# Merged phase: later up steps after attention, two down tiles either side of the heads, and a separate output for the second half

## Chip, cores and metric

The kernel runs on one core of one Trainium2 chip. The metric is the device time of one launch in microseconds; the lower the better. It is a single program with TensorE (PE), VectorE (DVE), ScalarE (ACT), GpSimd (POOL) and SyncE (SP), in f32 nearly throughout. SP issues all DMAs.

## What is computed

Eight sequences of 1024 tokens with 256 features go through four residual blocks, each normalised before and after:

```python
# per sequence, x is (1024, 256)
attention over the 16 heads of each token: Q, K, V = x @ W.T + b, scores = Q_q . K_k / 4, softmax, then @ Wo.T + bo
mixture of 16 experts (4 of them per token, chosen by group) plus a shared expert
bidirectional state-space block: conv, silu, a scan over 1024 steps with 16 states, out_w, proj_w
feed-forward "BitLinear": h = relu(x @ w_fc.T ...) ** 2 (1024 wide), y = h @ w_proj.T
```

In the notation of the kernel, a block's close is layer norm of its output, residual add into `xt`, and layer norm of that for the next block (`ln_stats`, `ln_rstd`, `ln_apply`, `add_residual`). The weights of the BitLinear block are made ternary and merged with a low-rank term once, ahead of everything.

## The kernel before

After a set-up phase and a phase with the attention of sequence 0, the program has one phase for each sequence `seq` (the loop at the end of `build`). Such a phase holds the experts, then the state-space block in 8 units of 16 states, and then a **merged stage**: the feed-forward block of `seq` together with the attention of `seq + 1` (flag `then`, true for seven of the eight). All engines meet in a barrier at the end of the phase.

A sequence is 8 tiles of 128 tokens (`NT`), in two halves of 4 tiles (`CT`). Each engine has its order written out by hand, and they meet only through semaphores. In the merged stage the order is:

- **PE**, rounds i = 0 to 7: `scores(i)` (24 matmuls recorded), transposes and projections for tile i + 2, and in between the feed-forward's `up(s)` steps (two per token half and 128 hidden features; 16 in all, numbers 8 to 15 for the second half) and `bit_down(n)` tiles (8 matmuls each; n = 0 to 3 for the first half, tokens 512 to 1023, 4 to 7 for the second half). `UP_AT`, `DOWN_AT` and `XN_AT` say in which round which of them stand; `XN_AT` is the transposition of the second half's normalised input, which all of ups 8 to 15 need. Then `heads()`: for every tile a transpose of the attention output (`heads_t`) and the projection with Wo. Then `pe_close`: 8 transposes for the next phase.
- **DVE**: `products(i + 1)`, `maxima(i)`, `outputs(i - 1)` in each round, 4 us a large operation; then the feed-forward's close `f_close`, then `dve_close`, which evacuates `heads()` (`out_proj`, L774) and closes the attention block.
- **POOL**: `pre_add` (L799, part of the sum for the scores) and `probs` (L542, probabilities times values), the `rstd` steps and the residual adds (L473).
- **ACT**: exponentials, evacuations, `relu` and `square` (L1924, L1933), the copies of the down tiles (`bit_out`, L1937), `norm_close` (L1815), and in `act_close` the copies of the heads (L699) and of the last transposes (L492).
- **SP**: `store_heads(i)` writes each tile's attention output to DRAM (L569), `load_heads` reads it back in another layout as `An` (L578), `x_store` writes the finished half of `seq` (L1188), `load_moe` loads the expert weights of the next phase (L584, L585).

The down tiles of both halves are evacuated into `ytok`, and the feed-forward result of both halves is added into `xt` and stored from there. So `dve_close`, which writes `ytok` and (with POOL) `xt` for the next sequence, waits for all feed-forward adds (`f_added`), and POOL's attention adds wait for both output stores (`x_out`). The weights `WpT` of the down tiles are at 16 KB, in the way of `wuT`, so `load_moe` comes after the down tiles.

## Time and profile before

| | us |
|---|---|
| median of 3 timed runs (6636.35 to 6637.27) | 6636.92 |
| the profiled execution, its own time | 6625.42 |
| its span | 6623.6 |
| PE busy | 5575.1 (84%) |
| DVE busy | 5277.5 (80%) |
| POOL busy | 4311.5 (65%) |
| ACT busy | 3180.0 (48%) |

The rows further down come from the profiled execution, which is 11.5 us shorter than the median of the timed runs. Times in them count from the start of the span. In a timeline a row is a run of like instructions: start, length, engine, line, operation, output and inputs, count, and in brackets the idle time ahead of it with what ended it. The first merged stage lies at 884 to 1044 us of the span; the other six have the same shape.

### The profile page before, as it was taken

The numbers are of one execution on the slowest core, as the hardware profiler recorded it, in microseconds if no ns is written. First come the engines' busy times: TensorE is split into PE (matmuls) and PEld (weight loads), VectorE is DVE, ScalarE is ACT, GpSimd is POOL, SyncE is SP. The second block draws the span as 40 slices with busy tenths as digits, with TensorE's granted clock in tenths as the row PEclk, the third lists the DMA queues.
The fourth block names the chain that finished last, engine by engine and source line by source line (L and its number), as shares of the span: only waits on it lengthen the run. The fifth ranks groups of instructions, "written<-read, shape, count | busy, mean of one in ns | idle before, by whom it ended". The sixth has DMA issues, their size and how long they took to land. (4 is left out here: it accounts for less than half of the span.)

```text
span 6623.6 us, 57737 instructions
## 1 busy us (share of the span) xinstructions
PE 5575.1 (84%) x17964; PEld 3176.4 (48%) x17964; DVE 5277.5 (80%) x5936; ACT 3180.0 (48%) x6694; POOL 4311.5 (65%) x2638
## 2 busy tenths in 40 slices
PE   5788898787988879888789887898878888888887
PEld 3444455443644436444365444554445544454444
DVE  5579975799758997499974999659987599865995
ACT  1156631576316762166522675227742377424673
POOL 3269861699617886188761996629965399644984
PEclk8899999999999999999999999999999999999998
DMA  2101111111111111011120111101111011110110
GB/s 79 46 33 48 39 36 51 36 49 48 25 49 42 46 52 45 29 42 46 51 56 13 45 49 51 55 10 49 46 49 54 14 52 45 43 47 20 49 49 29
DMA packets 252055, 284.57 MB, mean 43 GB/s; under 512 B 144954, under 2 KB 209378, under 8 KB 245860
## 3 DMA queue, kind: packets, MB, share of 16 engines
q1 hardware_dynamic: 251748, 280.88, 13.2%
q8 instruction: 143, 2.34, 0.1%
q14 instruction: 164, 1.34, 0.1%
HBM read 259.76 MB, written 21.07 MB: 42 GB/s over the span
## 5 line engine op out<-in xcount | busy, mean ns | idle before, releaser
L2082 POOL TENSOR_TENSOR wk<-wk 128x1024 f32<-128x1024 f32 x1024 | 2381.4, 2360 | 23.0 <-DVE wk L1383 14.2
L1373 DVE TENSOR_TENSOR_SCAN wk<-ps,wk 128x1024 f32<-128x1024 f32 x1024 | 2315.6, 2281 | 91.4 <-ACT ps L1910 58.8
L1594 PE MATMUL ps<-wk,ident 128*128 128x512 f32 x4096 | 2029.5, 623 | 24.1 <-DVE wk L1393 24.1
L1910 ACT ACTIVATE ps<-wk,Aneg 128x255 f32<-128x255 f32 x4096 | 1702.0, 462 | 702.3 <-DVE wk L1373 690.9
L1594 PEld LDWEIGHTS ps<-wk,ident 128*128 128x128 f32 x4096 | 750.6, 200 | 653.4 <-issue 612.7
L1383 DVE TENSOR_TENSOR wk<-wk,ps 128x1024 f32<-128x1024 f32 x800 | 959.7, 1200 | 11.0 <-issue 10.9
L438 POOL TENSOR_SCALAR rstd<-mv 128x4 f32<-128x4 f32 x128 | 30.6, 239 | 1056.6 <-DVE mv L430 1055.5
L1589 PE MATMUL ps<-wk,sel 112*128 112x256 bf16 x800 | 230.6, 288 | 497.1 <-DVE wk L1383 488.9
L1537 PE MATMUL ps<-xnp,inT 128*128 128x256 f32 (+1 forms) x2048 | 559.6, 399 | 85.1 <-ACT wk L1780 62.7
L542 POOL TENSOR_TENSOR wk<-wk 128x4096 f32<-128x4096 f32 x64 | 530.7, 8294 | 59.9 <-ACT wk L693 59.9
L1537 PEld LDWEIGHTS ps<-xnp,inT 128*128 128x128 f32 x2048 | 395.5, 198 | 329.9 <-issue 117.2
L2010 POOL TENSOR_TENSOR wk<-wk 128x1024 f32<-128x1024 f32 x224 | 521.0, 2360 | 3.2
L1228 DVE TENSOR_TENSOR wk<-wk,ps 128x512 f32<-128x512 f32 x192 | 131.8, 687 | 435.0 <-PE ps L1640 434.2
L1589 PEld LDWEIGHTS ps<-wk,sel 112*128 112x128 bf16 x800 | 77.9, 97 | 821.8 <-DVE wk L1383 780.7
L1356 DVE SCALAR_TENSOR_TENSOR wk<-ps,convw,wk 128x256 f32<-128x256 f32 x768 | 369.5, 483 | 62.5 <-ACT wk L1822 43.0
L1634 PE MATMUL ps<-xnp,wk 128*128 128x512 f32 x768 | 395.4, 639 | 21.1 <-PEq L71 21.1
L1640 PE MATMUL ps<-xnp,wk 128*128 128x512 f32 x768 | 374.5, 610 | 0.0
L1878 ACT ACTIVATE wk<-ps 128x512 f32<-128x512 f32 x192 | 114.6, 597 | 522.8 <-PE ps L1634 522.8
L631 PE MATMUL ps<-wk,ident 128*128 128x256 f32 x1536 | 357.4, 390 | 4.4 <-DVE wk L738 3.3
L1500 PE MATMUL ps<-wk 128*128 128x256 f32 x1536 | 346.1, 382 | 0.0
L799 POOL TENSOR_TENSOR wk<-wk 128x1024 f32<-128x1024 f32 x64 | 152.2, 2379 | 294.2 <-DVE wk L722 294.2
L722 DVE TENSOR_TENSOR wk<-wk,ps 128x4096 f32<-128x4096 f32 x64 | 282.5, 4415 | 70.5 <-ACT wk L680 70.5
(192 smaller groups left out, 7361.9 us busy)
## 6 DMA issues: line engine op xcount, KB each, us to landing
wk<-bc_scr SPq DMA_DIRECT2D x312, 512.0 KB, 3.6
wk<-in_wgT SPq DMA_DIRECT2D x8, 1536.0 KB, 7.7
wk<-in_wuT SPq DMA_DIRECT2D x8, 1536.0 KB, 10.8
wk<-in_wdn SPq DMA_DIRECT2D x8, 1536.0 KB, 6.9
wk<-in_x SPq DMA_DIRECT2D x16, 512.0 KB, 8.1
wk<-in_x SPq DMA_DIRECT2D x8, 1024.0 KB, 5.7
o_scr<-wk SPq DMA_DIRECT2D x64, 128.0 KB, 3.0
wk<-o_scr SPq DMA_DIRECT2D x32, 256.0 KB, 3.5
```

Source lines behind the costliest of these rows:

```text
L542: return engine.tensor_tensor(prodO[i % 2][:, heads], Es[i % 2][:, heads].rearrange("p q (a k) -> p q a k", a=1).broadcast_to([P, n, D, H] ...
L631: mm = nc.tensor.matmul(s_slot(), ident[:], prodS[i % 2][:, d, :], start=(d == order[0]), stop=(d == order[-1]))
L1356: V.scalar_tensor_tensor(out=o, in0=x[:, s:s + MC], scalar=convw[:, d, e, TAPS - 1 - j:TAPS - j], in1=o, op0=ALU.mult, op1=ALU.add)\
L1373: V.tensor_tensor_scan(h, in_time(d, flat(decay(m))), h, 0.0, ALU.mult, ALU.add).then_inc(scanned, 1)
L1383: V.tensor_tensor(hc[w % RC], hb[m % DS], col(c_row()).broadcast_to([P, NDI, MC]), ALU.mult)\
L1537: mm = nc.tensor.matmul(o, inT[:, d, k, row:row + P], xnp[:, k, x0:x0 + (XW if kind == X else MC)], start=(k == 0), stop=(k == KC - 1))
L1594: mm = nc.tensor.matmul(bank(j), ident[:], h[:, 2 * j:2 * j + 2, :] .rearrange("p e t -> p (e t)"), start=first, stop=last)
L1634: mm = nc.tensor.matmul(bank(s % 2), wgT[:, k, j * P:(j + 1) * P], xnT[:, k, c * CH:(c + 1) * CH], start=(k == 0), stop=(k == KC - 1))
L1640: mm = nc.tensor.matmul(bank(2 + s % 2), wuT[:, k, j * P:(j + 1) * P], xnT[:, k, c * CH:(c + 1) * CH], start=(k == 0), stop=(k == KC - 1))
L1910: nc.scalar.activation(decay(m)[:, e, rest(d)], dl[g % 2][:, e, rest(d)], ACT.Exp, scale=Aneg[:, d, e, n:n + 1]).then_inc(dA_done, 1)
L2010: nc.gpsimd.tensor_tensor(hb[n], hb[n], col(Bb[j % 2][:, i, :]).broadcast_to([P, NDI, MC]), ALU.mult).then_inc(pw, 1)
L2082: nc.gpsimd.tensor_tensor(hb[n], du[g % 2], col(Bb[j % 2][:, n % NB, :]) .broadcast_to([P, NDI, MC]), ALU.mult).then_inc(dbu, 1)
```

## The change

- Loop order: down tiles 0 to 3 stand one per round in rounds 3 to 6. The second half's transposes and all of ups 8 to 15 stand in round 7.
- After the loop PE does down tiles 4 and 5, the heads, down tiles 6 and 7, and then the last transposes. ACT follows that order; `act_heads` is split off from `act_close`. Down tiles 5 and 7 use PSUM bank 7, which holds the softmax reciprocals, so PE waits for all attention outputs ahead of tile 5 (`outputs_made`).
- The second half's feed-forward output goes to a buffer of its own (`fy`), with statistics of its own (`fst`, `fmv`, `frstd`), and its residual is a copy (`fx`), made by a DMA from `xt` to `fx` inside the chip (`x_keep`). It is normalised by DVE and added by POOL as their last steps in the phase, and stored from `fy`. That store's semaphore `f_stored` lives outside the phases and is waited for in the next phase, ahead of the load of `wdn` and of the next inputs.
- The first half's close leaves the loop: DVE takes its statistics after the last attention output, POOL and ACT follow behind the loop.
- `dve_close` waits only for the first half's adds, ahead of `out_proj(1)`; POOL waits for the first half's store only ahead of its second attention add, and for `fx` ahead of the first.
- Buffers move: `An` to 64 KB, `WpT` to 24 KB (its load now also waits for all projections of the state-space block, `out_mm`), `xnr` and `vs` to 16 KB. `load_moe` now waits for all up steps and stands behind the first half's store.

The diff, cut to its core:

```diff
+        f_stored = ctx.enter_context(nc.semaphore("f_stored"))
...
-        xnr = [area((24 + i) * KB, KC, P) for i in range(2)]
-        vs = [area((26 + i) * KB, D, H) for i in range(2)]
+        xnr = [area((16 + i) * KB, KC, P) for i in range(2)]
+        vs = [area((18 + i) * KB, D, H) for i in range(2)]
...
-        An = area(24 * KB, NT, C)
+        An = area(64 * KB, NT, C)
...
         mbias = [area(at_bias + i * (NT // NCH), NT // NCH) for i in range(2)]
-        nbias = mbias + [area(11 * KB + KB // 2 + i * (NT // NCH), NT // NCH) for i in range(3)]
+        nbias = mbias + [area(128 * KB + i * (NT // NCH), NT // NCH) for i in range(3)]
+        fy, fx = [area((120 + 4 * i) * KB, NT // NCH, C) for i in range(2)]
+        fst, fmv, frstd = [area(128 * KB + KB // 4 + n, NT, w) for n, w in ((0, 6), (NT * 6, 2), (NT * 8, 1))]
+        frstd = frstd.rearrange("p i a -> p (i a)")
...
         WfT = area(0, KC, HF)
-        WpT = area(16 * KB, NF, C)
+        WpT = area(24 * KB, NF, C)
...
-        OWN, NEXT = (st, mv, rstd), (xst, xmv, xrstd)
+        OWN, NEXT, LAST = (st, mv, rstd), (xst, xmv, xrstd), (fst, fmv, frstd)
...
-                return transposed, project_qk, project_v, scores, heads, pe_close
+                def outputs_made():
+                    pe.wait_ge(o_made, NT)
+
...
 
-                def act_close():
+                def act_heads():
 
                     for i in range(NT):
                         act.wait_ge(an_t, i + 1)
                         nc.scalar.copy(AnT[:, :, i * P:(i + 1) * P],
                                        bank(i % 4)[:, 0:C].rearrange("p (k t) -> p k t", k=KC)).then_inc(ant_ev, 1)
+
+                def act_close():
                     xn_scalar(act, cs, 0, 0, (0, 2))
 
-                return x_evac, spread_q, spread_v, exps, act_close
+                return x_evac, spread_q, spread_v, exps, act_heads, act_close
...
 
-                def dve_close():
+                def dve_close(f_added=None):
 
                     out_proj(0)
                     ln_stats(dve, cs, ytok, 0, 0, wo_ev)
+                    if f_added:
+                        dve.wait_ge(f_added, CT)
                     out_proj(1)
...
                     pool.wait_ge(raw_in, 16)
-                    if x_out:
-                        pool.wait_ge(x_out, 16 * NCH)
                     add_residual(pool, cs, 0, 0, x_raw)
                     ln_rstd(pool, cs, 1, 1)
                     ln_rstd(pool, cs, 0, 2)
+                    if x_out:
+                        pool.wait_ge(x_out, 16)
...
             NB0 = 2
-            UP_AT = {0: (2, 3), 1: (4, 5), 2: (6, 7), 5: (8, 9, 10), 6: (11, 12, 13), 7: (14, 15)}
-            DOWN_AT = {3: (0, 1), 4: (2, 3), 7: (4, 5, 6, 7)}
-            XN_AT = 5
+            UP_AT = {0: (2, 3), 1: (4, 5), 2: (6, 7), 7: tuple(range(NF, 2 * NF))}
+            DOWN_AT = {3: (0,), 4: (1,), 5: (2,), 6: (3,)}
+            XN_AT = 7
...
+                    return bank(6 - n % 2 if n < CT else 6 + n % 2)[:, 0:C]
 
...
                     sp.dma_start(sel[0:PARTS * NE, :, :], sel_scr).then_inc(sel_in, 16)
+                    if seq:
+                        sp.wait_ge(f_stored, 16 * seq)
                     sp.dma_start(wdn, a["wdn"]).then_inc(wdn_in, 16)
                     if then:
...
                     sp.wait_ge(dA_done, NDI * DS * NU)
+                    sp.wait_ge(out_mm, NU)
                     sp.dma_start(WpT, wp_scr).then_inc(wp_in, 16)
                     if then:
                         sp.wait_ge(sig, weighed(NU - 1))
                         sp_load_raw(sp, (seq + 1) * NT)
 
-                    def x_store(n):
-
-                        c = 1 - n
-                        sp.wait_ge(f_added, CT * (n + 1))
-                        sp.dma_start(out.rearrange("s (i p) c -> (s i) p c", p=P)
-                                     [seq * NT + c * CT:seq * NT + (c + 1) * CT, :, :]
-                                     .rearrange("i p c -> p i c"), xt[:, c * CT:(c + 1) * CT, :]).then_inc(x_out, 16)
+                    rows_out = out.rearrange("s (i p) c -> (s i) p c", p=P)
+
+                    def x_keep():
+                        sp.wait_ge(m_added, NT)
+                        sp.dma_start(fx, xt[:, 0:CT, :]).then_inc(fx_in, 16)
+
+                    def x_store_first():
+                        sp.wait_ge(f_added, CT)
+                        sp.dma_start(rows_out[seq * NT + CT:(seq + 1) * NT, :, :].rearrange("i p c -> p i c"),
+                                     xt[:, CT:, :]).then_inc(x_out, 16)
+
+                    def x_store_last():
+                        sp.wait_ge(f_added, 2 * CT)
+                        sp.dma_start(rows_out[seq * NT:seq * NT + CT, :, :].rearrange("i p c -> p i c"),
+                                     fy).then_inc(f_stored, 16)
 
                     if then:
-                        store_heads, load_heads, load_moe = sp_heads(sp)
-                        for i in range(NT):
+                        x_transposed, store_heads, load_heads, load_moe = sp_heads(sp)
+                        for i in range(NT - 2):
                             store_heads(i)
-                        x_store(0)
+                        x_transposed()
+                        x_keep()
+                        for i in range(NT - 2, NT):
+                            store_heads(i)
                         load_heads()
-                        x_store(1)
+                        x_store_first()
+                        sp.wait_ge(h_mm, 2 * NF)
                         load_moe()
                         sp.wait_ge(wt_in, 64)
                     else:
-                        x_store(0)
-                        x_store(1)
+                        x_keep()
+                        x_store_first()
+                    x_store_last()
+                    sp.wait_ge(fx_in, 16)
                     sp.wait_ge(wf_in, 16)
                     sp.wait_ge(wp_in, 16)
-                    sp.wait_ge(x_out, 16 * NCH)
+                    sp.wait_ge(x_out, 16)
+                    if not then:
+                        sp.wait_ge(f_stored, 16 * NSEQ)
 
...
 
-                        c = 1 - n
-                        if what == "stats":
-                            ln_stats(dve, fcs, ytok, c, n, f_ev, n * CT)
+                        if n == 0:
+                            ln_stats(dve, fcs, ytok, 1, 0, f_ev, 0)
+                        elif what == "stats":
+                            ln_stats(dve, fcs, fy, 0, 1, f_ev, CT, to=LAST)
                         else:
-                            ln_apply(dve, fcs, ytok, c, n)
+                            ln_apply(dve, fcs, fy, 0, 1, fy, to=LAST)
 
                     if then:
...
                             close_step(0, CLOSE_LAST[i], 3, 1)
-                        if i == 5:
-                            f_close(0, "stats")
                     if then:
                         outputs(NT - 1)
+                    f_close(0, "stats")
+                    if then:
+                        dve_close(f_added)
                     f_close(1, "stats")
                     f_close(1, "apply")
-                    if then:
-                        dve.wait_ge(f_added, NT)
-                        dve_close()
 
                 @block.tensor
...
                             pe.wait_ge(wp_in, 16)
+                        if then and n == CT + 1:
+                            outputs_made()
...
                             project_v(i + 2)
+                    bit_down(CT)
+                    bit_down(CT + 1)
                     if then:
                         heads()
+                    bit_down(CT + 2)
+                    bit_down(CT + 3)
+                    if then:
                         pe_close()
 
...
                         act.wait_ge(f_mm, n + 1)
-                        nc.scalar.copy(ytok[:, FTILES[n], :], f_slot(n)).then_inc(f_ev, 1)
+                        nc.scalar.copy(ytok[:, FTILES[n], :] if n < CT else fy[:, n - CT, :], f_slot(n)).then_inc(f_ev, 1)
...
                             norm_close(mcs, ytok if NORM_LAST[i] == 1 else xt, 0, 2 + NORM_LAST[i] - 1)
-                        if i == 6:
-                            norm_close(fcs, ytok, 1, 4)
+                    norm_close(fcs, ytok, 1, 4)
+                    bit_out(CT)
+                    bit_out(CT + 1)
+                    if then:
+                        act_heads()
+                    bit_out(CT + 2)
+                    bit_out(CT + 3)
                     if then:
                         act_close()
...
                                 norm_bias(mcs, 0, 3 + level, 2 + level - 1)
-                        if i == 5:
-                            ln_rstd(pool, fcs, 1, 0)
-                            norm_bias(fcs, 1, 0, 4)
-                        if i == 6:
-                            add_residual(pool, fcs, 1, 0)
-                    ln_rstd(pool, fcs, 0, 1)
-                    add_residual(pool, fcs, 0, 1)
+                    ln_rstd(pool, fcs, 1, 0)
+                    norm_bias(fcs, 1, 0, 4)
+                    add_residual(pool, fcs, 1, 0)
+                    pool.wait_ge(fx_in, 16)
                     if then:
                         pool_close(x_out)
+                    ln_rstd(pool, fcs, 0, 1, to=LAST)
+                    for i in range(CT):
+                        pool.wait_ge(fcs[4], CT + i + 1)
+                        nc.gpsimd.tensor_tensor(fy[:, i, :], fx[:, i, :], fy[:, i, :], ALU.add).then_inc(f_added, 1)
```

## Rows read from the trace of the kernel before

**Rows 1.** The page, part 1: busy time, share of span, instructions.

```profile
PE 5575.1 (84%) x17964; PEld 3176.4 (48%) x17964; DVE 5277.5 (80%) x5936; ACT 3180.0 (48%) x6694; POOL 4311.5 (65%) x2638
```

**Rows 2.** SP's timeline in the drain: start us, us until last issue, line, count.

```profile
1015.73 1.93 SPq L578 DMA_DIRECT2D wk<-o_scr  x4
1023.20 0.38 SPq L1188 DMA_DIRECT2D out_x<-xt  x1
```

**Rows 3.** The page, part 6: DMA issues, KB each, median us to landing.

```profile
out_x<-xt SPq DMA_DIRECT2D x16, 512.0 KB, 3.5
```

**Rows 4.** PE's timeline: first merged stage, start of next phase, last down tiles.

```profile
921.69 5.45 PE L631 MATMUL ps<-wk,ident 128*128 128x256 f32 x24
...
934.03 5.45 PE L631 MATMUL ps<-wk,ident 128*128 128x256 f32 x24
...
973.35 5.42 PE L1690 MATMUL ps<-xnp,wk 128*128 128x512 f32 x12 [1.17 <-ACT xnp L492]
...
1002.94 14.08 PE L1704 MATMUL ps<-wk 128*128 128x256 f32 x64 [1.72 <-ACT wk L1933]
1018.57 1.05 PE L641 MATMUL ps<-ident,wk 128*128 128x128 f32 x6 [1.54 <-DMA wk<-o_scr]
...
1023.78 1.10 PE L657 MATMUL ps<-wk 128*128 128x256 f32 x4 [1.91 <-DVE ytok L774]
...
1038.66 2.89 PE L483 MATMUL ps<-ident,ytok 128*128 128x128 f32 x8 [8.23 <-DVE ytok L449]
1044.22 3.75 PE L1634 MATMUL ps<-xnp,wk 128*128 128x512 f32 x4 [2.67 <-PEq L71]
1047.77 3.15 PE L1640 MATMUL ps<-xnp,wk 128*128 128x512 f32 x4
1050.75 1.04 PE L483 MATMUL ps<-ident,ytok 128*128 128x128 f32 x8
...
6598.76 14.08 PE L1704 MATMUL ps<-wk 128*128 128x256 f32 x64 [2.25 <-ACT wk L1933]
```

**Rows 5.** DVE's timeline, first merged stage: a loop round, then the drain.

```profile
927.17 0.42 DVE L733 TENSOR_REDUCE mx<-ps 128x16 f32<-128x256 f32 x1 [1.78 <-PE ps L631]
...
1003.97 3.16 DVE L542 TENSOR_TENSOR wk<-wk 128x2048 f32<-128x2048 f32 x1
...
1012.25 0.42 DVE L768 TENSOR_TENSOR wk<-wk,ps 128x256 f32<-128x256 f32 x1
...
1019.71 2.20 DVE L449 TENSOR_SCALAR ytok<-ytok,mv,rstd 128x256 f32<-128x256 f32 x4 [1.54 <-POOL rstd L440]
1023.21 0.76 DVE L774 TENSOR_TENSOR ytok<-ps,bo 128x256 f32<-128x256 f32 x2 [1.29 <-POOL xt L473]
...
1030.82 2.18 DVE L449 TENSOR_SCALAR ytok<-ytok,mv,rstd 128x256 f32<-128x256 f32 x4
...
1036.14 1.38 DVE L449 TENSOR_SCALAR ytok<-ytok,mv,rstd 128x256 f32<-128x256 f32 x4
1037.87 2.93 DVE L449 TENSOR_SCALAR ytok<-xt,mv,rstd 128x256 f32<-128x256 f32 x4 [0.35 <-POOL rstd L440]
```

**Rows 6.** POOL's timeline, first merged stage.

```profile
941.92 2.35 POOL L799 TENSOR_TENSOR wk<-wk 128x1024 f32<-128x1024 f32 x1
944.24 8.81 POOL L542 TENSOR_TENSOR wk<-wk 128x4096 f32<-128x4096 f32 x1
...
1020.20 2.97 POOL L473 TENSOR_TENSOR xt<-xt,ytok 128x256 f32<-128x256 f32 x4 [0.60 <-DVE ytok L449]
```

**Rows 7.** ACT's timeline: end of the first merged stage, and the last sequence.

```profile
1041.59 1.07 ACT L492 COPY xnp<-ps 128x512 f32<-128x512 f32 x2 [13.91 <-PE ps L483]
...
6594.13 2.06 ACT L1815 ACTIVATE ytok<-ytok,wk,rstd 128x256 f32<-128x256 f32 x4
```

**Rows 8.** Stretches: busy us (count) per engine, PEclk granted, DMA share, GB/s.

```profile
1038.00:1042.00 4.00, 2.76 (x8) 1.16 (x8) 2.81 (x4) 0.41 (x1) 2.65 (x4) 0.50 0.00 0
...
1048.00:1051.00 3.00, 3.00 (x7) 1.17 (x7) 0.84 (x3) 0.60 (x1) 0.00 (x0) 0.62 0.92 365
```

More of the change, by code:

```diff
@@ L589, in load_moe, with x_transposed @@
                     sp.wait_ge(raw_in, 16)
-                return store_heads, load_heads, load_moe
+                def x_transposed():
+                    sp.wait_ge(x_mm, NT)
+                return x_transposed, store_heads, load_heads, load_moe
             def pe_att(pe):
@@ L662, in pe_close @@
                     xn_tensor(pe, cs, 0, 2, (0, 2))
-                return transposed, project_qk, project_v, scores, heads, pe_close
+                def outputs_made():
+                    pe.wait_ge(o_made, NT)
+                return transposed, project_qk, project_v, scores, outputs_made, heads, pe_close
             def act_att(act):
@@ L834, in _ @@
                 sp.wait_ge(brow_in, 16)
-                store_heads, load_heads, load_moe = sp_heads(sp)
+                _, store_heads, load_heads, load_moe = sp_heads(sp)
                 for i in range(NT):
@@ L842, in _ @@
             def _(pe):
-                transposed, project_qk, project_v, scores, heads, pe_close = pe_att(pe)
+                transposed, project_qk, project_v, scores, outputs_made, heads, pe_close = pe_att(pe)
                 transposed(0)
@@ L862, in _ @@
             def _(act):
-                x_evac, spread_q, spread_v, exps, act_close = act_att(act)
+                x_evac, spread_q, spread_v, exps, act_heads, act_close = act_att(act)
                 x_evac(0)
@@ L1008, in build @@
                 "cm sig gated out_mm out_ev xn_mm xn_ev xe_mm xe_ev xe_nb c_part kept pw psig",
-                "sel_in wt_in nb_made h_mm relu_done sq_done f_mm f_ev x_out",
+                "sel_in wt_in fx_in nb_made h_mm relu_done sq_done f_mm f_ev x_out",
             )
@@ L1024, in build @@
                  cm, sig, gated, out_mm, out_ev, xn_mm, xn_ev, xe_mm, xe_ev, xe_nb, c_part, kept, pw, psig) = ms_
-                (sel_in, wt_in, nb_made, h_mm, relu_done, sq_done, f_mm, f_ev, x_out) = fs_
+                (sel_in, wt_in, fx_in, nb_made, h_mm, relu_done, sq_done, f_mm, f_ev, x_out) = fs_
                 e_added, e_xn_ready = ecs[5], ecs[7]
@@ L1117, in f_slot @@
                 def f_slot(n):
-                    return bank(6 - n % 2)[:, 0:C]
+                    return bank(6 - n % 2 if n < CT else 6 + n % 2)[:, 0:C]
                 def evacuated(piece):
@@ L1707, in _ @@
                     if then:
-                        transposed, project_qk, project_v, scores, heads, pe_close = pe_att(pe)
+                        transposed, project_qk, project_v, scores, outputs_made, heads, pe_close = pe_att(pe)
                     pe.wait_ge(e_ev, NT)
@@ L1936, in bit_out @@
                         act.wait_ge(f_mm, n + 1)
-                        nc.scalar.copy(ytok[:, FTILES[n], :], f_slot(n)).then_inc(f_ev, 1)
+                        nc.scalar.copy(ytok[:, FTILES[n], :] if n < CT else fy[:, n - CT, :], f_slot(n)).then_inc(f_ev, 1)
                     if then:
-                        x_evac, spread_q, spread_v, exps, act_close = act_att(act)
+                        x_evac, spread_q, spread_v, exps, act_heads, act_close = act_att(act)
                         x_evac(0)
@@ L1966, in _ @@
                             norm_close(mcs, ytok if NORM_LAST[i] == 1 else xt, 0, 2 + NORM_LAST[i] - 1)
-                        if i == 6:
-                            norm_close(fcs, ytok, 1, 4)
+                    norm_close(fcs, ytok, 1, 4)
+                    bit_out(CT)
+                    bit_out(CT + 1)
+                    if then:
+                        act_heads()
+                    bit_out(CT + 2)
+                    bit_out(CT + 3)
                     if then:
```

1 line of the change is left out of this document (removed).

## The prediction

> **What bounds the kernel now.** I read the page's busy times first [rows 1]: TensorE is busy 84% and VectorE 80% of the span, so neither alone is the bound, and the question belongs to one stage. The change touches the drain of the merged phase, which runs seven times (sequences 0 to 6, one period about 809 us), and in a simpler form once for the last sequence. The DMA-issue timeline of SP [rows 2] gives its frame in the first instance: the transposed reload of the heads, An, is issued at 1015.73 us, the second output store at 1023.20. The next phase starts at 1044.22, where TensorE issues again [rows 4].
>
> TensorE's timeline [rows 4] shows two regimes. Up to the last up step it is almost without gaps: it is the bound there. A round with two up steps lasts 934.03 - 921.69 = 12.34 us; one with two down tiles 3.45 us more, since four tiles take 14.08 with their tail and a tile, less overlap, 3.45. Then four down tiles run from 1002.94, heads start at 1018.57 after 1.54 us of waiting for the An load, and stall again 1.91 us on VectorE. After heads TensorE is idle 8.23 us, does 8 transposes, and idles again. VectorE's timeline [rows 5] says why: the last attention output is ready only at 1012.67; VectorE then serves the feed-forward close (normalisation at 1019.71, GpSimd's residual adds ending 1023.17 [rows 6]) before it takes the first output projection at 1023.21. The attention close then is one serial chain, from 1030.82 to 1040.80 on VectorE, and ScalarE's copies of the transposes end at 1042.66 [rows 7]. The barrier adds 1.5 us.
>
> **The change part by part.**
> 1. *Loop order.* Down tiles 0 to 3 go one per round in rounds 3 to 6, and all eight later up steps into round 7. TensorE's total is the same: what leaves rounds 3 and 4 comes back behind the scores of round 7. So I leave the start of down tile 4 at 1002.9. What moves is attention. Rounds 3 to 6 drop to a round of 12.3 us or less. Can the other engines follow? GpSimd needs 2.35 + 8.81 = 11.16 us a round [rows 6]; VectorE was idle 1.78 us in the 12.34 us round [rows 5], so it needs about 10.6. Walking the waits forward: scores 4 starts at 946.4, scores 5 at 958.7, scores 6 at 971.0, scores 7 (no projection in round 6) at 979.75, which is just when GpSimd's pre-add 7 ends (979.65); scores 7 ends at 985.05. GpSimd's product 6 then ends at 988.45, VectorE sums it by 993.5, and round 7's own part (1003.97 to 1012.67, 8.7 us [rows 5]) ends at 1002.15. So the last attention output comes 10.5 us earlier than 1012.67.
> 2. *Up steps at round 7.* The transposes, ScalarE's copies with 1.17 us of idle [rows 4], and eight ups of 1.72 us (a third of the 5.42 us of three, less overlap) run from 985.05 to 1001.0; rectify and squares until 1002.9. This agrees with point 1. Cost 0.
> 3. *Heads between the down tiles.* An is ready 1018.57 - 1012.67 = 5.9 us after the last output, so at 1008.1. Heads start after two down tiles: 1002.94 + 2 x 3.45 = 1009.85. Slack 1.8 us; the 1.54 us wait goes. ScalarE's evacuation of tile 5 precedes its head copies: +0.2. The new wait of down tile 5 for all attention outputs (its bank holds the softmax reciprocals) is met 4.2 us ahead; behind it all TensorE would queue.
> 4. *The VectorE stall goes.* Before, the third projection started at 1023.78 and the chain's head at 1030.82: 7.04 us. Unstalled, the third projection starts 3.1 us after heads begin. So the chain's head is at 1009.85 + 0.2 + 3.1 + 7.04 = 1020.2, 10.6 us earlier. VectorE's new wait for the first half's residual is met: stats at 1002.2, GpSimd 1.9, ScalarE's apply 2.06 [rows 7] behind the squares, adds until 1009.4, against its need at 1017. Down tiles 6 and 7 (6.9 us) run under the chain, until about 1026.6.
> 5. *The attention close* keeps its length, 1040.80 - 1030.82 = 9.98 us: VectorE ends it at 1030.2. GpSimd's wait for the first output store (landing 3.5 us after issue [rows 3], issued at 1009.6) is met ten us ahead.
> 6. *The second half's close is new behind it.* Its four statistics and aggregates 1.75 us; GpSimd's rstd 0.08 + 1.35; apply and adds 1023.17 - 1019.71 = 3.46 us [rows 5, 6]. Sum 6.65: GpSimd ends at 1036.9. SP then issues the store: 0.4 us for the issue [rows 2], 0.2 for the waits behind it, so 1037.5. It is no longer waited for inside the phase. Barrier 1.5: next start 1039.05. TensorE's last transposes and ScalarE's copies (to about 1032) are covered.
> 7. *Costs taken at nothing.* The 512 KB residual copy inside the chip: the nearest row is 3.5 us for an output store of equal size [rows 3]; it is issued near 983, and the next store on SP's queue waits for an output until 993. WpT's load waits for the last projection (about 891) and is used at 939. The raw input queued behind it is used after 1020. The expert weights are now issued about 1010 instead of 1023.6, and covered. The next phase's wait for the store (3.5 us) delays only loads used well into its expert stage. Without cover each would cost at most its landing time.
> 8. *The last sequence.* ScalarE's 2.06 us apply between rectify 13 and 14 [rows 7] moves behind the squares. TensorE did not stop for it; its wait ahead of the down tiles was 2.25 us there against 1.72 in the merged phases [rows 4]: 0.5 us gained.
>
> **Sum.** 1044.2 - 1039.05 = 5.15 us a phase, seven times 36.0, plus 0.5: 36.5 us. On the profiled execution 6625.4 - 36.5 = 6588.9; the median of the three timed runs is 11.5 us above that execution, so 6636.9 - 36.5 = 6600.4. Bounds of what no row shows: SP as the last engine into the barrier costs 0 to 1.6 us; ScalarE's interleaving 0 to 0.5. That makes 4.1 to 5.9 a phase: 6595 to 6608. I take 5.15, since the issue row and the barrier row are both direct.
>
> **A rule weighed.** VectorE's four applies last 2.93 us beside GpSimd's adds and 1.38 without them [rows 5]. The Trainium skill, "SBUF — State Buffer", section "Who interferes with whom", says that the two share a port pair which one instruction holds whole; the rows agree, and by that rule, too, the new close is slow for the same reason. The sum already uses the contended 3.46.
>
> **Rivals.**
> *A, the next phase starts on a worse clock.* The granted clock was 0.50 of full in the last transposes, after 8.23 us of idle, and still 0.62 in the stretch 4 to 7 us into the next phase [rows 8]. Before, transposes came 5.6 us ahead of the phase start; now they end 8 us ahead and idle follows. If the full clock (2.4 instead of 1.2 GHz) comes later, the first transposes of the expert stage, on its chain, slip by 0.6 to 0.8 (a second group of matmuls at 3.75 instead of 3.15) and are 1.85 longer (2.89 against 1.04) [rows 4]: 2.6 us, so 18 us in all: 6619. The idle lengths (8.2 and 8) are nearly equal, which speaks for no change. The Trainium skill, "TensorE: Matmul & The Clock Gate", section "What's actually happening", says that recent activity releases a throttled default; by it, either side is open.
> *B, it starts warmer.* At full clock from the start the transposes come up to 1.9 us earlier (VectorE's apply allows no more): 13 us, 6587.
> *C, the attention loop does not catch up.* Rounds with one down tile have GpSimd at 11.16 of 12.3 us, and scores 7 meets its pre-add with 0.1 us to spare. Each us of slip beyond the 1.8 us of slack delays heads by one. A slip of 4 us gives 3 a phase: 6615.
> *D, slower: An still lands late.* The mechanism is rival C in full: the last output stays at 1012.67, heads start at 1018.57, the chain's head is at 1028.7 (only the VectorE stall gone), its end 1038.7, and the second half's close of 6.65 + 0.6 us, which before lay ahead of it, now follows: 1046.0 instead of 1042.66. That is 3.3 us lost a phase, 23 in all: 6660. It turns from gain to loss where heads start after 1015.0, an output later than 1009.1, an advance below 3.6 us. The 12.34 us round with two ups, an equal load, speaks against it.
> *E, the change does not do what it says,* as a queue on SP (the copy, the new wait ahead of the expert weights) takes the gain: no change, 6637.
>
> **How the numbers follow.** Forecast 0.60, A 0.11, B 0.09, C 0.10, D 0.07, E 0.03. The range from 6586 to 6620 takes in forecast, A, most of B and of C: about 0.85. 0.2% is 13.3 us, about what a measurement of this kernel can tell; faster than 6623.7 holds forecast, A, B and most of C, 0.86; within 0.2% 0.06 (E, part of C); slower 0.08.
>
> **What would show it.** Right: in the first merged phase the last head store at 1002.5 (not 1013), first head transpose at 1009.9 without a wait on the An load, down tiles 6 and 7 at full clock between heads and the last transposes, GpSimd's last adds ending near 1037, the next phase at 1039. Wrong: VectorE or TensorE idle behind GpSimd's products in rounds 5 to 7 (C, D); the expert stage's transposes later than 6.5 us after the phase start, where 1050.75 - 1044.22 is 6.5 (A); SP's last store far from GpSimd's last add (E).

## The result and the profile after

The changed kernel takes 6598.94 us (median of 5, 6596.87 to 6603.84), against 6636.35 for the kernel before on the same chip: ratio 0.9948, 95% interval 0.9934 to 0.9962. A second set of timed runs (`after_again` below) gave 6597.86 against 6632.87: 0.9950, 0.9936 to 0.9963. That is 37 and 35 us; the forecast was 36.5 us and 6600.4. The profiled execution took 6598.75 us, its span 6597.0.

SP's timeline of the first merged stage after, to be held against [rows 2]: start, length until the last issue, engine, line, copy, count.

```profile
925.45 62.10 SPq L573 DMA_DIRECT2D o_scr<-wk  x6
987.66 0.94 SPq L1206 DMA_DIRECT2D wk<-xt  x1
996.41 8.10 SPq L573 DMA_DIRECT2D o_scr<-wk  x2
1007.16 1.91 SPq L582 DMA_DIRECT2D wk<-o_scr  x4
...
1041.14 0.39 SPq L1215 DMA_DIRECT2D out_x<-wk  x1
1043.34 0.32 SPq L1147 DMA_DIRECT2D wk<-sel_scr  x1
```

The stage begins some 4 us later than in the first trace, for reasons that lie before it (below), so times are best counted from its own marks. **The drain stretch**, from the issue of the first head store to the next phase's first load, is 1043.34 - 925.45 = 117.89 us. In the kernel before it is:

```profile
921.09 91.96 SPq L569 DMA_DIRECT2D o_scr<-wk  x8
...
1044.19 0.33 SPq L1132 DMA_DIRECT2D wk<-sel_scr  x1
```

1044.19 - 921.09 = 123.10. So the stretch is 5.21 us shorter. It repeats: 123.1 in six of the seven phases before (one 123.5), 117.9 in six of the seven after (one 118.3). TensorE (PE) after, the answers to [rows 4]:

```profile
991.58 14.01 PE L1723 MATMUL ps<-xnp,wk 128*128 128x512 f32 x32 [1.17 <-ACT xnp L496]
1007.31 7.17 PE L1739 MATMUL ps<-wk 128*128 128x256 f32 x32 [1.72 <-ACT wk L1973]
1014.32 0.82 PE L648 MATMUL ps<-ident,wk 128*128 128x128 f32 x6
...
1022.11 1.97 PE L664 MATMUL ps<-wk 128*128 128x256 f32 x8 [0.34 <-DVE ytok L786]
1023.91 7.07 PE L1739 MATMUL ps<-wk 128*128 128x256 f32 x32
1032.31 0.44 PE L487 MATMUL ps<-ident,ytok 128*128 128x128 f32 x2 [1.33 <-DVE ytok L453]
...
1043.37 3.75 PE L1667 MATMUL ps<-xnp,wk 128*128 128x512 f32 x4 [8.42 <-PEq L71]
...
1049.70 1.04 PE L487 MATMUL ps<-ident,ytok 128*128 128x128 f32 x8
```

All eight ups are one run, two down tiles follow, and the first head transpose has no bracket: An does not stop it. VectorE's stall inside the heads is down from 1.91 to 0.34 us. The other two tiles fill the time in which TensorE stood idle for 8.23 us, and its idle time is now at the very end. VectorE, then GpSimd and ScalarE after, answering to [rows 5 to 7]:

```profile
996.30 2.29 DVE L546 TENSOR_TENSOR wk<-wk 128x2048 f32<-128x2048 f32 x1
...
1003.70 0.42 DVE L780 TENSOR_TENSOR wk<-wk,ps 128x256 f32<-128x256 f32 x1
...
1024.45 2.19 DVE L453 TENSOR_SCALAR ytok<-ytok,mv,rstd 128x256 f32<-128x256 f32 x4
...
1031.52 2.94 DVE L453 TENSOR_SCALAR ytok<-xt,mv,rstd 128x256 f32<-128x256 f32 x4 [0.36 <-POOL rstd L444]
...
1037.60 2.19 DVE L453 TENSOR_SCALAR wk<-wk 128x256 f32<-128x256 f32 x4 [1.55 <-POOL wk L444]
```

```profile
1038.09 2.96 POOL L2172 TENSOR_TENSOR wk<-wk 128x256 f32<-128x256 f32 x4 [0.60 <-DVE wk L453]
```

```profile
1034.99 1.07 ACT L496 COPY xnp<-ps 128x512 f32<-128x512 f32 x2 [3.60 <-PE ps L487]
```

Counted from the start of down tile 4 (1007.31; so the last output, at 1003.70 + 0.42, stands at -3.19, and ScalarE's last copies end at 1034.99 + 1.07, which is 28.75), the prediction's steps in this stage stand so:

| us after down tile 4 begins | before | predicted | after |
|---|---|---|---|
| last attention output ready | 9.73 | -0.8 | -3.19 |
| heads start on PE | 15.63 | 6.9 | 7.01 |
| VectorE begins the attention close | 27.88 | 17.3 | 17.14 |
| VectorE ends it | 37.86 | 27.3 | 27.15 |
| GpSimd's last add ends | 37.71 | 34.0 | 33.74 |
| ScalarE's last copies end | 39.72 | about 29 | 28.75 |
| next phase begins on PE | 41.28 | 36.1 | 36.06 |

### The profile page after: what moved, and what is told of

The parts are those of the page before. It is cut to its first block and busy times, and to the rows that moved or that the text cites. A ratio compares the mean times of both kernels' runs of the same rounds, so it can differ in the third digit from the quotient of the medians.

```text
span 6597.0 us, 57790 instructions
## 1 busy us (share of the span) xinstructions
PE 5575.0 (85%) x17964; PEld 3184.5 (48%) x17964; DVE 5270.5 (80%) x5936; ACT 3180.3 (48%) x6694; POOL 4313.5 (65%) x2638
## 5 line engine op out<-in xcount | busy, mean ns | idle before, releaser
L1862 ACT ACTIVATE wk<-ps,convb,convw 128x256 f32<-128x256 f32 x224 | 126.5, 565 | 443.7 <-PE ps L1570 443.7
```

## Experiments

Every run was timed beside the kernel before on its own chip; the medians of that kernel lie between 6628 and 6636 us, so runs on different chips are compared by their ratios. "Stretch" is the drain stretch as defined above, given for all seven phases.

**after_again: the changed kernel once more.** No edit.

> The changed kernel once more, to see what repeats. Theory (the drain is the whole gain): the stretch from the first head store to the next phase's first load is 117.9 us in all seven merged phases, as in the first profile (123.1 before, so 5.2 us a phase), and any difference between executions lies in other stretches, where single stretches are 1.7 us longer with a granted clock below 1.00. Rival (part of the gain is lost to something that the change does at the start of the state-space stage): the stretch between the first two stores to bc_scr is again 52.55 us in most sequences and never 50.87 in all. Time 6597 to 6604.

Measured: 6597.86 us; stretches 117.9 in four phases, 118.3 in one and 117.1 in two. The two are short because their first head store was issued later: counted from down tile 4, the next phase began after 36.0 us in them too. The stretch between the first two stores to `bc_scr`, the first unit of the state-space stage, was 50.85 us in two phases and 52.55 in six. The first trace of the changed kernel has two and six as well; the kernel before has 50.87 in all eight. So the sign by which the rival was to be known did come. Work and order there are the same. The stretches view of the changed kernel, 12 us that begin 6.9 us ahead of the first of the two stores, once in sequence 2 and once in sequence 1 (columns as in [rows 8]):

```profile
1981.90:1993.90 12.00, 11.26 (x46) 8.92 (x45) 1.32 (x3) 5.98 (x10) 1.74 (x3) 0.88 0.21 70
1178.00:1190.00 12.00, 11.26 (x52) 9.21 (x51) 1.29 (x3) 6.01 (x10) 1.73 (x3) 1.00 0.18 57
```

The same 24 recorded matmuls of a down tile of the experts, in that order:

```profile
1186.76 5.45 PE L1533 MATMUL ps<-wk 128*128 128x256 f32 x24
```

```profile
1990.69 7.13 PE L1533 MATMUL ps<-wk 128*128 128x256 f32 x24
```

The granted clock was 0.88 against 1.00, and the matmuls 1.68 us longer: the difference of the two stretches. This is outside the drain, and it varies from phase to phase.

**before_again: the kernel before once more.** No edit.

> The kernel before once more, with its trace. Theory (executions differ only in stretches of lower granted clock outside the drain): the stretch from the first head store to the next phase is 123.1 us in all seven phases; the time is 6628 to 6637 us, and single unit stretches of the state-space stage may be 1.7 us longer or shorter than in the first trace. Rival (the kernel before has no such stretches of low clock, so the change brings them): every phase has 50.87 us between its first two stores to bc_scr.

Measured: 6632.62 us, against 6634.59 for the same kernel's other runs (0.9995, 0.9986 to 1.0004). The drain stretch was 123.1 in five phases, 122.3 and 122.7 in the other two (from down tile 4: 41.3 and 41.6 us, as in the first trace). The rival came out half: the first unit was again 50.87 us in all eight, but others were 1.6 to 2 us longer than in the first trace (expert stage 143.8 against 141.6, later units 58.04 against 56.38 and 63.29 against 61.64), and single phases took 806.5 to 812.8 us where they were 808.5 to 809.5 before. So low-clock stretches come in both kernels, in different places. That is why two single traces can differ by 26.6 us (spans 6623.6 and 6597.0) where the medians differ by 37: the seven drain stretches sum to 862.1 and 825.6, 36.5 less, the last sequence is 1.9 shorter (below), and the rest of the span gave some 12 back, six first units of 1.7 among it. Between the two later traces the spans differ by 34.8 (6631.5 and 6596.7) and the stretches by 36.6, so there all the rest comes to some 2.

**order_undone: loop order of before.**

```diff
-            UP_AT = {0: (2, 3), 1: (4, 5), 2: (6, 7), 7: tuple(range(NF, 2 * NF))}
-            DOWN_AT = {3: (0,), 4: (1,), 5: (2,), 6: (3,)}
-            XN_AT = 7
+            UP_AT = {0: (2, 3), 1: (4, 5), 2: (6, 7), 5: (8, 9, 10), 6: (11, 12, 13), 7: (14, 15)}
+            DOWN_AT = {3: (0, 1), 4: (2, 3)}
+            XN_AT = 5
```

> The changed kernel with the loop order of before (down tiles 0, 1 in round 3 and 2, 3 in round 4; ups 8 to 15 in rounds 5 to 7), all else as changed. Theory (the order in the loop is what brings the last attention output 10.5 us earlier, and without it the second half's close is 6.65 us of new work at the end): PE stops ahead of down tile 5 until the last output, heads start about 15.6 us after down tile 4 begins (7.0 in the changed kernel), stretch from first head store to next phase 126.6 us instead of 123.1 before, 6661 us in all: slower than before. Rival (the separate output and the heads between the down tiles carry the gain by themselves): 118 to 121 us a stretch, 6600 to 6620.

Measured: 6670.18 us against 6632.87, ratio 1.0059 (1.0045 to 1.0072); stretches 125.5 to 126.9. PE's timeline of this kernel:

```profile
1002.14 3.72 PE L1739 MATMUL ps<-wk 128*128 128x256 f32 x16 [1.72 <-ACT wk L1973]
1011.09 5.80 PE L1739 MATMUL ps<-wk 128*128 128x256 f32 x16 [5.23 <-issue]
1016.78 1.06 PE L648 MATMUL ps<-ident,wk 128*128 128x128 f32 x6
```

Down tile 5 stands 5.23 us in front of the wait for the last output, which comes at 1010.98; heads start 14.6 us after tile 4 begins (expected 15.6). This is rival D of the prediction, and its mechanism is shown: with the late output, the whole rest of the change is a loss of 2.8 us a phase, because the second half's close now follows the attention close. Seven times 2.8 is 19.5 of the 37 us by which the run is slower. The other 18 lie outside the stretch: single first units and phase starts are 1.7 to 2 us longer in its trace, as in the others, and the rest I did not follow. The time is 9 us above the 6661 expected; its profiled execution took 6663.69.

**heads_last: all four tiles ahead of the heads.**

```diff
-                    bit_down(CT)
-                    bit_down(CT + 1)
-                    if then:
-                        heads()
-                    bit_down(CT + 2)
-                    bit_down(CT + 3)
+                    for n in range(CT, 2 * CT):
+                        bit_down(n)
+                    if then:
+                        heads()
```

(and the same on ScalarE with `bit_out` and `act_heads`)

> The changed kernel with all four down tiles ahead of the heads on PE and ScalarE; order of the loop and separate output stay. Theory (heads between the tiles hides two tiles, 6.9 us, under the attention close): heads start 13.8 us after down tile 4 begins, stretch 117.9 + 6.9 = 124.8 us, 6599 + 48 = 6647 us, slower than before by 0.16%. Rival (An was the bound, so the place of the heads is worth only the 1.5 us of its wait): about 119.5 us, 6610.

Measured: 6647.46 us against 6632.87, 1.0023 (1.0013 to 1.0032); stretches 124.8 in six phases and 125.2 in one. Exactly two tiles are lost.

```profile
1005.67 14.08 PE L1739 MATMUL ps<-wk 128*128 128x256 f32 x64 [1.72 <-ACT wk L1971]
1019.59 0.82 PE L648 MATMUL ps<-ident,wk 128*128 128x128 f32 x6
```

An is there; the heads start 13.9 us after tile 4, when the tiles let them. With the second half's close at the end, an early output alone gains nothing: the stretch is 1.7 us longer than before.

**heads_last_close_first: the second half's close ahead of the attention close.** On top of heads_last, on VectorE (and likewise on GpSimd):

```diff
-                    if then:
-                        dve_close(f_added)
                     f_close(1, "stats")
                     f_close(1, "apply")
+                    if then:
+                        dve_close(f_added)
```

> As heads_last, and VectorE and GpSimd close the second half of the feed-forward block ahead of the attention close, as in the kernel before (its own output buffer stays). What is left of the change is the loop order and the buffer. Theory (VectorE's wait for GpSimd's adds, 1.3 us, is all that the buffer saves in that place): stretch 121.8 us, 6627 us. Rival (the earlier attention outputs shorten the drain by themselves): below 119 us, under 6610.

Measured: 6633.30 us against 6632.87, 1.0002 (0.9993 to 1.0011); stretches 121.8 in three phases, 123.2 to 123.5 in four. In the first merged stage the close takes VectorE's time just as in the kernel before; only the wait for GpSimd's adds is gone, and the projections follow without a bracket:

```profile
1024.92 2.20 DVE L453 TENSOR_SCALAR wk<-wk 128x256 f32<-128x256 f32 x4 [1.61 <-POOL wk L444]
1027.04 0.74 DVE L786 TENSOR_TENSOR ytok<-ps,bo 128x256 f32<-128x256 f32 x2
```

Loop order and buffer without the interleaved heads: no measurable gain. The time is 6 us above the 6627 expected. In part that is the four longer phases, and the granted clock tells them from the other three. In the 4 us that begin 6.9 us after the heads start it was 1.00 in the three phases of 121.8, and 0.57 or 0.72 in the four of 123.2 to 123.5. The second merged stage:

```profile
1838.00:1842.00 4.00, 4.00 (x16) 3.14 (x14) 2.49 (x11) 0.75 (x2) 0.14 (x1) 0.57 0.39 131
```

**filler: PE busy up to the barrier and beyond.**

```diff
                         pe_close()
+                        for _ in range(14):
+                            nc.tensor.matmul(bank(1), ident[:], r2[:, 0, :], start=True, stop=True)
```

> The changed kernel with 14 matmuls of 512 columns (about 6.0 us at full clock) on PE behind the last transposes of a merged phase, whose results nobody reads. They fill the idle time up to the barrier. Theory A/B of the prediction (the clock at the start of the next phase is set by what PE did just before, and is on the path there): granted clock 1.00 in the first 3 us of the next phase instead of 0.50, the transposes of the expert stage up to 1.9 us earlier, stretch from phase start to first bc_scr store 140 instead of 142 us, 13 us in all: 6586. Rival (the clock there is not on the path, or is low again anyway): 6599, no change.

Measured: 6650.12 us against 6634.59, 1.0023 (1.0014 to 1.0033). My size was wrong: 14 took 12.18 us, twice what I had put down, since one such f32 matmul is two recorded ones; they ended after everything else and the stretch became some 124.5 in most phases (122.99 the shortest). But the run still answers its question. PE at the start of the next phase:

```profile
1035.77 12.18 PE L1806 MATMUL ps<-wk,ident 128*128 128x512 f32 x28
1049.48 1.96 PE L1667 MATMUL ps<-xnp,wk 128*128 128x512 f32 x4 [1.53 <-PEq L71]
...
1053.18 1.41 PE L487 MATMUL ps<-ident,ytok 128*128 128x128 f32 x8
1055.76 6.01 PE L1660 MATMUL ps<-rwT,xnp 128*128 128x16 f32 x32 [1.16 <-ACT xnp L496]
```

and the granted clock in two stretches there:

```profile
1049.40:1052.40 3.00, 2.92 (x7) 1.43 (x8) 1.69 (x8) 1.88 (x2) 1.06 (x2) 1.00 0.64 149
1058.00:1061.00 3.00, 3.00 (x16) 3.00 (x16) 0.00 (x0) 0.00 (x0) 0.00 (x0) 0.50 0.19 58
```

At full clock (2.4 GHz) the transposes came 3.7 us into the phase instead of 6.3. In the next group, 32 small matmuls, the granted clock then fell to the half (1.2 GHz), and the group took 6.01 instead of 3.75 us. The start was at 1.00 in all seven phases. From phase start to first `bc_scr` store it was 144.2 us in the phase shown here, 140.9 in the next and 141.9 in the other five, against 141.5 to 142.1 in six phases of the changed kernel and 145.0 in one. So the better clock was given back, which is the answer to rival B. Rival A's condition, a worse clock than before, did not come about in the traces of the changed kernel.

**filler_short: six of them.** `range(14)` becomes `range(6)`.

> The changed kernel with 6 matmuls of 512 columns behind PE's last transposes, results unread. In the run with 14 they took 12.18 us, ran 6.6 us past the others' end and lengthened the stretch to 124.5 us; PE then was at full clock at the start of the next phase, yet the expert stage did not get shorter. Six take 5.2 us and end before the barrier. Theory (a better clock in the first 5 us of the phase is given back in the next stretches of low clock there, so rivals A and B of the prediction have no price): stretch 117.9, from phase start to first bc_scr store 142 us (141.9 to 144 as without), 6595 to 6603. Rival B of the prediction: 140 us there, 6586.

Measured: 6601.67 us against 6628.12, 0.9957 (0.9942 to 0.9972); stretches 117.9, and 141.5 to 143.8 to the first `bc_scr` store. In the first merged stage the fillers took 5.32 us and left 3.28 us of idle before the phase, and its first matmuls took 3.75 us, as without them. In the later stages they took 6.5 to 6.6 us and left some 1.8 us of idle (2.1 in one), and in five of the seven phases the start was at full clock. The first of these five, and then the same place in the changed kernel:

```profile
1849.75 1.96 PE L1667 MATMUL ps<-xnp,wk 128*128 128x512 f32 x4 [1.84 <-PEq L71]
...
1853.44 1.41 PE L487 MATMUL ps<-ident,ytok 128*128 128x128 f32 x8
1856.02 5.71 PE L1660 MATMUL ps<-rwT,xnp 128*128 128x16 f32 x32 [1.17 <-ACT xnp L496]
```

```profile
1852.56 1.03 PE L487 MATMUL ps<-ident,ytok 128*128 128x128 f32 x8
1854.76 4.07 PE L1660 MATMUL ps<-rwT,xnp 128*128 128x16 f32 x32 [1.17 <-ACT xnp L496]
```

The phases begin at 1849.71 and 1846.90. So the transposes come 3.7 us into the phase instead of 5.7, and the group behind them ends after 12.0 us instead of 11.9. Its granted clock:

```profile
1850.00:1853.00 3.00, 3.00 (x8) 1.14 (x7) 1.45 (x9) 1.59 (x2) 1.26 (x2) 1.00 0.63 157
1859.00:1862.00 3.00, 3.00 (x14) 3.00 (x15) 0.00 (x0) 0.24 (x1) 0.00 (x0) 0.50 0.03 10
```

In all five it was 142.0 us to the first `bc_scr` store. The stretch was not made longer here, so this run shows the theory without the flaw of the longer one: the gain that rival B put on a full clock at the start was nil.

**deferred: the second half's close in the next phase.** The main edits on VectorE, GpSimd and SP (the same steps leave the merged stage, and the counts of `f_added` and its like move by one close, `F0`):

```diff
+                    if seq:
+                        ln_stats(dve, fcs, fy, 0, 0, to=LAST)
                     shared(1)
+                    if seq:
+                        ln_apply(dve, fcs, fy, 0, 0, fy, to=LAST)
...
                     ln_rstd(pool, ecs, 1, 0)
+                    if seq:
+                        ln_rstd(pool, fcs, 0, 0, to=LAST)
+                        (four adds fy = fx + fy)
...
                     if seq:
+                        sp.wait_ge(f_added, CT)
+                        sp.dma_start((output rows of seq - 1, first half), fy).then_inc(f_stored, 16)
                         sp.wait_ge(f_stored, 16 * seq)
```

> The changed kernel with the second half's feed-forward close moved out of the merged phase into the start of the next one: VectorE's statistics and applies stand beside its first expert steps, GpSimd's adds behind its first rstd, SP's store ahead of the load of wdn. Theory (the close behind the attention close is 6.65 us of the drain, and only ScalarE's copies of the last transposes would end the phase without it): the phase ends 1.5 us behind those copies, stretch 117.9 - 5.8 = 112.1 us; the next phase hides 3.9 us of VectorE work while it waits for PE, so its 142 us stay; 41 us in all: 6558, and lower if PE's shorter idle leaves the clock up. Rival (VectorE's work at the start of the expert stage is on the path there): stretch 112.1, but 142 becomes 145 to 147 us, 6580 to 6595.

Measured: 6554.83 us against 6634.59, 0.9878 (0.9865 to 0.9892); stretches 112.1 to 112.4; 141.8 to 142.2 from phase start to first `bc_scr` store in seven of eight. VectorE at the start of the next phase:

```profile
1042.41 1.38 DVE L453 TENSOR_SCALAR ytok<-xt,mv,rstd 128x256 f32<-128x256 f32 x4 [1.55 <-POOL rstd L444]
...
1046.93 2.20 DVE L453 TENSOR_SCALAR wk<-wk 128x256 f32<-128x256 f32 x4 [0.97 <-POOL wk L444]
1051.36 0.23 DVE L1287 TENSOR_SCALAR wk<-wk 128x128 f32<-128x128 f32 x1 [2.23 <-ACT wk L1924]
```

The moved work fills idle time, and 2.23 us of waiting remain behind it. So the close behind the attention close was 117.9 - 112.3 = 5.6 us of path in every phase of the changed kernel. Seven of these make 39 us of the 46 that lie between the two ratios (0.9948 and 0.9878 of 6635). Of the other 7, some 5 are first units: in this trace three took 52.55 us, in that of the changed kernel six.

**heads_after_one: heads behind one tile.**

```diff
                     bit_down(CT)
-                    bit_down(CT + 1)
                     if then:
                         heads()
+                    bit_down(CT + 1)
                     bit_down(CT + 2)
```

(and the same on ScalarE with `bit_out` and `act_heads`)

> The changed kernel with the heads after one down tile (three behind them). In its trace the An load is issued 0.15 us before down tile 4 begins and so is there about 2.7 us into it: earlier than one tile's 3.45 us. Theory (the start of the heads sets the end of the phase one for one): heads 3.45 us earlier, the wait on An at most 0.1 us, stretch 114.5 us, 24 us in all: 6575. Rival (An or the first half's close on ScalarE holds them): heads stop for An, or the ScalarE copies of the heads wait for its four applies; 116.5 us, 6589.

Measured: 6581.86 us (6566.82 to 6588.73) against 6628.12, 0.9928 (0.9916 to 0.9941); stretches 114.4 to 115.8. In the first merged stage no wait, in the second An is just too late:

```profile
1809.64 3.72 PE L1739 MATMUL ps<-wk 128*128 128x256 f32 x16 [1.72 <-ACT wk L1973]
1814.59 1.08 PE L648 MATMUL ps<-ident,wk 128*128 128x128 f32 x6 [1.22 <-DMA wk<-o_scr]
```

The wait on An was 0.59 to 1.22 us in four of the seven phases. In the three without it heads start 3.6 us after tile 4 begins instead of 7.0, and the stretch is 3.45 us shorter. So the start of the heads does set the end one for one, until An limits it; one tile is the limit. In time the step was worth less than expected: 13 us by the two ratios (0.9948 and 0.9928), where 24 were expected and the stretches sum to 20.5 less. All eight first units took 50.87 us in its trace, and that profiled execution is the fastest of the five by 12 us; what the other four lost I did not follow.

**deferred_heads_one: both.**

> Both together: the second half's close in the next phase, and heads after one down tile. Without the close at the end, the last transposes end the phase; three down tiles (10.4 us) now end just behind the attention close, so it is 0.4 us less than the full 3.45: stretch 112.3 - 3.0 = 109.3 us, 6555 - 21 = 6534 us. Rival (the tiles on PE are the bound by now and hold the transposes back by more): 111 us, 6545.

Measured: 6532.59 us against 6628.12, ratio 0.9857 (0.9843 to 0.9870), stretches 109.0 to 109.8. The last three tiles are now the longest thing:

```profile
1018.44 10.52 PE L1750 MATMUL ps<-wk 128*128 128x256 f32 x48
1028.80 1.04 PE L487 MATMUL ps<-ident,ytok 128*128 128x128 f32 x8
```

This version beats both kernels of the case. By the two ratios (0.9857 and 0.9948 of before) it is 0.9% or some 60 us below the changed one, and the seven stretches sum to 59.7 us less.

## Why the prediction was right, and where its steps missed

**TensorE's total and the start of tile 4 (points 1, 2): held.** The ups are one run of 14.01 us behind 1.17 us of waiting, and 1.72 us of idle ahead of the tiles, as before. From the issue of the first head store to down tile 4 it is 1002.94 - 921.09 = 81.85 us before and 1007.31 - 925.45 = 81.86 after.

**The last attention output (point 1): direction right, size off.** The term said 10.5 us earlier; it was 9.73 + 3.19 = 12.9. One part is VectorE's own product, 2.29 us instead of the 3.16 of [rows 5]. I carried the 8.7 us of round 7 over as a fixed sum. In the kernel before, GpSimd added the first half's residual inside the loop, which pushed its last product into VectorE's; order_undone, where that add is behind the loop but the order is the old one, has 2.29 us as well, and its output comes 8.84 us after tile 4 begins instead of 9.73. So 0.9 us is this and 12.0 the order. The Trainium skill ("SBUF — State Buffer", "Who interferes with whom") says that a VectorE instruction with two SBUF inputs contends with a GpSimd one that reads SBUF; the 3.16 and 2.29 us agree. GpSimd's last product, before and after, ended 1.0 us behind the start of VectorE's (1003.97) and 0.1 us behind it (996.30):

```profile
1000.43 4.55 POOL L542 TENSOR_TENSOR wk<-wk 128x2048 f32<-128x2048 f32 x1
```

```profile
991.91 4.51 POOL L546 TENSOR_TENSOR wk<-wk 128x2048 f32<-128x2048 f32 x1 [0.74 <-ACT wk L703]
```

The rest of the difference to the forecast came from GpSimd running some 1.6 us further ahead of PE than my walk had it. Neither moved the end, since heads had slack: An was issued 0.15 us before tile 4 began.

**Heads between the tiles (points 3, 4): held**, and undone alone it costs 6.9 us a phase (heads_last). With the second half's close at the end it pays only with the early output (order_undone: 8 us lost). Heads between the tiles with the old loop order and the old order of the closes was not run, so the place of the heads is not measured singly.

**The attention close and the second half's close (points 5, 6): held within 0.3 us.** The interval from VectorE's first apply to GpSimd's last add was 16.6 us, the sum of 9.98 and 6.65. Deferred shows that the last 5.6 us of it were on the path.

**Costs taken at nothing (point 7): nothing in the drain showed them.** The copy of the residual was issued at 987.66, 8.75 us ahead of the next head store; the stretch is what the sum has without it. Each was not taken out singly.

**The last sequence (point 8): mis-sized.** The term was 0.5 us. From the start of its down tile 0 to the last store's issue it was 6619.01 - 6562.70 = 56.3 us before and 6592.34 - 6537.91 = 54.4 after, 1.9 us less. The four applies between the rectifications gave the 0.5 us (1.72 us of idle against 2.25 in [rows 4]); the other 1.4 us is that ScalarE's applies for the second half's input are now done between down tiles, and PE's transposes no longer wait for them:

```profile
6579.52 1.82 PE L483 MATMUL ps<-ident,ytok 128*128 128x128 f32 x8 [1.05 <-ACT ytok L1815]
```

```profile
6554.06 1.06 PE L487 MATMUL ps<-ident,ytok 128*128 128x128 f32 x8 [0.51 <-issue]
```

before, then after. (In `before_again` it was 59.6 us, with the granted clock at 0.89 in the ups and in the last down tiles, where it was 1.00 in the first trace.) I had read the order of the loop only for the seven merged stages.

**Rivals.** D came true as soon as the order was undone, with its mechanism. A and B: the clock in the first 3 us of the phase was 0.50 as before. In six of the seven phases it rose sooner, and the transposes came 5.6 to 5.8 us in instead of 6.3 to 6.6. That brought nothing: from phase start to first `bc_scr` store it was 141.9 to 142.1 us in five of these six (145.0 in one), against 141.5 to 141.7 before. The two filler runs showed that even a full clock there is given back by the next group. C: GpSimd never held PE in the rounds with one down tile; they were 12.34 to 12.36 us by PE's own work. E: SP issued the last store 0.09 us behind GpSimd's last add (1041.05 and 1041.14).

**Base of the sum.** Subtracting from the profiled execution would have given 6588.9; subtracting from the median was right. One trace is one draw of where the low-clock stretches fall, and the first trace of the kernel before was on the short side of its runs (6624.67 to 6637.86 in `before_again`). That the total fits to 2 us is in part luck: the drain gave 36.5 us and the last sequence 1.9, not 0.5, and the places outside the drain gave back 1 to 3 us that no term of the sum had.

## What to carry to other kernels

Moving work to a later place in a loop costs nothing where the same engine bounds the loop and does the work later. What it is worth depends on what the other engines' last result starts. Here the early output and the buffer without the interleaved heads were worth 0.4 us a phase (heads_last_close_first), the place of the heads without the early output lost 2.8 (order_undone), and together they gained 5.2. When a chain of small steps closes a stage, put independent work of the large engine under it, and ask next which of the small steps the following stage does not need; those belong into its idle time. Measure a phase-wise change by the stretch it touches, phase by phase, before the whole time.

## What was not expected of the hardware

The granted clock dips in stretches of steady work, and the same matmuls take 5.45 or 7.13 us from one phase to the next. The dips fell in different places in each trace, in the kernel before too, and moved single phases by up to 6 us. In the first unit they came in 12 of the 16 phases of the two traces of the changed kernel and in none of 16 of the kernel before, so their place may depend on what came earlier in time. They are not tied to the change as such: heads_after_one has all of its edits and none in eight, the other experiments on it three to six. What sets them stays open. And keeping TensorE busy ahead of a phase moved the low clock from its first matmuls to the group of 32 small ones, with no gain to the phase.
